# Eight batches through four transformer layers and a last attention stage: how the last stage is entered, and which engine rounds the gelu

### What does this kernel compute?

```
for i in range(4):                                   # L0: 8 batches, 256 x 256, 16 heads of 64
    h = _ln(x, ...);  x = _mha(self-attention) @ w_sa_o + b + x
    h = _ln(x, ...);  x = _mha(q from h, k and v from context) @ w_ca_o + b + x
    h = _ln(x, ln3_g[i], ln3_b[i])
    x = gelu(h @ w_ff1[i] + b_ff1[i], approximate=False) @ w_ff2[i] + b_ff2[i] + x
# L1: 8 heads of width 256, context of 77 rows and 192 columns
Q, K, V = x @ Wq, context @ Wk, context @ Wv
attn = softmax(where(mask, Q K^T / 16, -inf));  out = (attn V) @ Wo + x
return layernorm(out) * gamma + beta
```

### Which lines change?

- The meeting of the engines is gone. The first product unit waits for the counters of what it overwrites: the last gelus (`c_gl`) and the last residual addition (`c_xr`). The layer norm that stage C prepared for a batch after the last is gone with it.
- Two of the four Wk chunks are split inside the last FFN, half a chunk each in batches 2 to 5: high part on ACT, low part on POOL. Units 0 to 7 read Wk from W1's upper half.
- The other ten chunks have landing places and an order of their own (one chunk between single units, mostly); four of the low parts (Wo) are made by POOL, so VectorE makes six in the last stage where it made twelve. The first transposition of x goes behind unit 11.
- At the turn from the first half to the second, PE runs the first units of the second half between the parts of the first half's tail.
- In all four layers the rounding of gelu (`g_hi`) moves from VectorE (`tensor_copy`) to ACT, behind the gelu.

```diff
-        def barrier(eng, k):
-            eng.drain().then_inc(met, 1)
-            eng.wait_ge(met, 4 * k)
...
+        def wk_hi(act, i):
+            src, (hi, lo) = wk_half(i)
+            if i % 2 == 0:
+                act.wait_ge(f_in[i // 2], 16)
+            act.activation(hi, src, ACT.Copy).then_inc(k_hi, 1)
+        def wk_lo(pool, i):
+            src, (hi, lo) = wk_half(i)
+            pool.wait_ge(k_hi, i + 1)
+            pool.tensor_tensor(lo, src, f(hi), ALU.subtract).then_inc(k_lo, 1)
...
             act.activation(g_raw[m % 4], f1[m % 4][:, 0:S], ACT.Gelu, bias=pk[:, 8 + m:9 + m])\
                 .then_inc(c_gl, 1)
+            if m >= 4 or mode != "first":
+                act.wait_ge(c_f2, N(4))
+            else:
+                act.wait_ge(b_pv, a.own - 1 + m // 2)
+            act.wait_ge(c_gl, N(0))
+            act.activation(g_hi[m % 4], g_raw[m % 4], ACT.Copy).then_inc(c_gh, 1)
...
-            dve.tensor_copy(g_hi[m % 4], g_raw[m % 4]).then_inc(c_gh, 1)
...
-        FINAL_ORDER = ([("w", 0), ("w", 1), ("u", 0), ("u", 1), ("w", 2), ("u", 2), ("u", 3), ("w", 3), ("u", 4),
-                        ("u", 5), ("w", 4), ("w", 5), ("u", 6), ("u", 7), ("w", 6), ("w", 7), ("u", 8), ("u", 9),
-                        ("w", 8), ("w", 9), ("u", 10), ("u", 11), ("w", 10), ("w", 11)]
-                       + [("u", u) for u in range(12, 16)])
+        FINAL_ORDER = [("w", 2), ("u", 0), ("u", 1), ("w", 3), ("u", 2), ("w", 4), ("u", 3), ("w", 5), ("u", 4),
+                       ("u", 5), ("w", 6), ("u", 6), ("w", 7), ("u", 7), ("w", 8), ("u", 8), ("w", 9), ("u", 9),
+                       ("w", 10), ("u", 10), ("w", 11), ("u", 11), ("u", 12), ("u", 13), ("u", 14), ("u", 15)]
...
+        def by_pool(i):
+            return i >= 4 and i % 2 == 1
...
-            turn(0)
...
+                if u == 0:
+                    pe.wait_ge(w_lo, NSTREAM)
+                    pe.wait_ge(c_gl, L * QK_USES)
+                    pe.wait_ge(c_xr, L * B)
...
+                if u == 11:
+                    turn(0)
...
+                if hb == 0:
+                    for i in range(16):
+                        g_unit(0, i)
+                else:
+                    slot(4, 4, 0, "turn")
+                    for i in (0, 1):
+                        g_unit(1, i)
+                    slot(4, 4, 0, "out")
+                    for i in (2, 3):
+                        g_unit(1, i)
+                    slot(4, 4, 1, "out")
+                    for i in range(4, 16):
+                        g_unit(1, i)
```

More of the change, by code:

```diff
@@ L43 @@
 NSTREAM = NA_HIGH + L * PER_LAYER
-NCHUNK = NSTREAM + 12
+K_HALVES = (2, 3, 4, 5)
 CW = B * KP
@@ L169, in build @@
         setup_v = sem("setup_v")
-        met = sem("met")
+        k_hi = sem("k_hi")
+        k_lo = sem("k_lo")
+        f_wh = sem("f_wh")
+        f_wl = sem("f_wl")
+        f_wo = sem("f_wo")
         ln_st = sem("ln_st")
@@ L247, in build @@
         out_done = sem("out_done")
-        f_in = [sem(f"f_in{i}") for i in range(8)]
+        f_in = [sem(f"f_in{i}") for i in range(12)]
         fv_ab = sem("fv_ab")
@@ L430, in high_lo, with wk_half @@
                 last.then_inc(w_lo, 1)
+        def wk_half(i):
+            at = i % 2 * 512
+            to = 4096 + i * 512
+            return landing[i // 2][:, at:at + 512], cols(W1, to, to + 512)
+        def wk_hi(act, i):
[7 more added lines that the diff above has]
+            pool.tensor_tensor(lo, src, f(hi), ALU.subtract).then_inc(k_lo, 1)
         def low_half(i):
@@ L1161, in build, with c_ends @@
         f1 = [sc[0], sc[1], pt[0], pt[1]]
+        def c_ends(a, mode):
+            return a.l == L - 1 and mode == "last"
         def c_slot_pe(pe, a, m, mode, b0=None):
@@ L1205, in c_slot_pe @@
                 b_proj_pe(pe, b0, m, "tail")
-            if new and m == 4:
+            if new and m == 4 and not c_ends(a, mode):
                 ln_turn(pe, a.uses + 1, a.lns + 1)
@@ L1212, in c_slot_act @@
             act.wait_ge(c_f1, N(0))
-            if m == 7:
+            if m == 7 and not c_ends(a, mode):
                 ln_hi(act, a.uses + 1)
@@ L1224, in c_slot_act @@
                 low_hi(act, a.l + 1, m - 5)
[L1226 to L1232, removed]
-            dve.tensor_copy(g_hi[m % 4], g_raw[m % 4]).then_inc(c_gh, 1)
+            if new and a.l == L - 1 and m == 4 and a.b in K_HALVES:
+                wk_hi(act, K_HALVES.index(a.b))
         def c_norm_dve(dve, a, m, mode, b):
+            if c_ends(a, mode):
+                return
             if m == 1:
@@ L1248, in c_slot_dve @@
             if mode != "tail":
-                if m == 7:
+                if m == 7 and not c_ends(a, mode):
                     ln_lo(dve, a.lns + 1)
-                c_copy_dve(dve, a, m, mode)
                 c_norm_dve(dve, a, m, mode, b)
@@ L1259, in c_slot_pool @@
         def c_slot_pool(pool, a, m, mode, b):
-            if m == 2:
+            if m == 2 and not c_ends(a, mode):
                 ln_rstd(pool, a.lns + 1)
@@ L1269, in c_slot_pool @@
                 low_lo(pool, a.l + 1, m - 6)
+            if a.l == L - 1 and m == 4 and b in K_HALVES:
+                wk_lo(pool, K_HALVES.index(b))
         def b_batches(eng, stage, l, slot, begin):
@@ L1305, in build @@
         yout = otr
-        landing = [landed[:, 3 * CH:4 * CH], staged[:, :], prob[:, :, :].rearrange("p m n -> p (m n)"),
-                   *(landed[:, i * CH:(i + 1) * CH] for i in (0, 1, 2, 4, 5))]
-        NLAND = len(landing)
-        FINAL_ORDER = ([("w", 0), ("w", 1), ("u", 0), ("u", 1), ("w", 2), ("u", 2), ("u", 3), ("w", 3), ("u", 4),
-                        ("u", 5), ("w", 4), ("w", 5), ("u", 6), ("u", 7), ("w", 6), ("w", 7), ("u", 8), ("u", 9),
-                        ("w", 8), ("w", 9), ("u", 10), ("u", 11), ("w", 10), ("w", 11)]
-                       + [("u", u) for u in range(12, 16)])
+        lands = [landed[:, k * CH:(k + 1) * CH] for k in range(6)]
@@ new lines, in build @@
+        landing = [lands[3], lands[2], lands[0], lands[1], staged[:, :], lands[3], lands[2],
+                   prob[:, :, :].rearrange("p m n -> p (m n)"), lands[4], lands[5], lands[0], lands[1]]
+        first_land = [None, lands[4], lands[5], lands[3]]
+        FINAL_ORDER = [("w", 2), ("u", 0), ("u", 1), ("w", 3), ("u", 2), ("w", 4), ("u", 3), ("w", 5), ("u", 4),
+                       ("u", 5), ("w", 6), ("u", 6), ("w", 7), ("u", 7), ("w", 8), ("u", 8), ("w", 9), ("u", 9),
+                       ("w", 10), ("u", 10), ("w", 11), ("u", 11), ("u", 12), ("u", 13), ("u", 14), ("u", 15)]
@@ L1318, in span, with wk_sync @@
         def span(a, n):
             return slice(a, a + n) if isinstance(a, int) else bass.ds(a, n)
+        def wk_sync(sp):
+            sp.wait_ge(b_pv, L * QK_USES)
+            for i in range(4):
+                sp.dma_start(landing[i], wts[NSTREAM + i, :, :]).then_inc(f_in[i], 16)
         def final_sync(sp):
[L1322 to L1331, removed]
@@ L1332, in final_sync @@
-            sp.wait_ge(w_lo, NSTREAM + 10)
+            free = {4: (w_lo, NSTREAM), 5: (k_lo, 2), 6: (k_lo, 4), 7: (c_gw, L * QK_USES), 8: (c_f2, L * QK_USES),
+                    10: (f_wl, 1), 11: (f_wl, 2)}
+            for i in range(4, 12):
+                if i in free:
+                    sp.wait_ge(*free[i])
+                sp.dma_start(landing[i], wts[NSTREAM + i, :, :]).then_inc(f_in[i], 16)
+            sp.wait_ge(f_wl, 3)
             sp.dma_start(staged[:, 0:B * KC].bitcast(I32), mask.rearrange("b k -> (b k)").partition_broadcast(P))\
@@ L1356, in chunk_dst @@
         def chunk_dst(i):
+            if i < 4:
+                return cols(W1, 4096 + i * CH, 4096 + (i + 1) * CH)
             j = (i - 4) // 2
-            at = i * CH if i < 4 else (j * CH if i % 2 == 0 else 4096 + j * CH)
+            at = j * CH if i % 2 == 0 else 4096 + j * CH
             return cols(W0, at, at + CH)
+        def by_pool(i):
+            return i >= 4 and i % 2 == 1
         def g_dst(i):
@@ L1379, in halves @@
                         slot(t, b4, k, "steady")
-                for k in range(4):
-                    slot(4 * hb + 4, 4, k, "tail")
+            for k in range(4):
+                slot(8, 4, k, "tail")
         def final_pe(pe):
@@ L1392, in turn @@
                 last.then_inc(f_tt, 1)
-            turn(0)
+            own = [what[1] for what in FINAL_ORDER if what[0] == "w" and not by_pool(what[1])]
             for u in range(16):
                 h, second = u % 8, u // 8
-                pe.wait_ge(w_lo, NSTREAM + (4 + 2 * (h // 2) + 2 if second else h // 2 + 1))
+                if u == 0:
+                    pe.wait_ge(w_lo, NSTREAM)
+                    pe.wait_ge(c_gl, L * QK_USES)
+                    pe.wait_ge(c_xr, L * B)
+                if second:
+                    pe.wait_ge(f_wl, own.index(4 + 2 * (h // 2)) + 1)
+                    pe.wait_ge(f_wo, h // 2 + 1)
+                elif h < 4:
```

(97 more changed lines are left out.)

5 lines of the change are left out of this document (removed).

### What does the profiler show before the change?

How to read it: one execution, slowest core, us unless ns; L and a number is a source line. 1 busy time by engine, 2 the same in 40 slices (tenths; PEclk the granted TensorE clock), 3 DMA queues, 4 the chain that set the end, 5 groups by cost and what they waited for, 6 DMA issues and landing times.

```text
span 3204.8 us, 80365 instructions
## 1 busy us (share of the span) xinstructions
PE 3075.0 (96%) x25640; PEld 2903.9 (91%) x25640; DVE 2567.4 (80%) x6090; ACT 2385.3 (74%) x7928; POOL 2203.6 (69%) x2686
## 2 busy tenths in 40 slices
PE   7999999999999999999999999999999999999898
PEld 6888999998889899999888889999888889999786
DVE  6888888877888788877787878887778888887677
ACT  6778788845787788864778778873778778883555
POOL 6776767777777667777766767777767776777111
PEclk9999999999999999999999999999999999999999
DMA  2000011101000001101000001100100001110200
GB/s 99 21 7 13 7 31 32 32 23 39 21 13 7 13 18 37 32 22 39 28 7 13 13 13 31 38 21 28 39 14 13 7 15 29 32 33 28 80 14 14
DMA packets 94534, 81.15 MB, mean 25 GB/s; under 512 B 76864, under 2 KB 80960, under 8 KB 94272
## 3 DMA queue, kind: packets, MB, share of 16 engines
q1 hardware_dynamic: 92400, 76.23, 8.6%
q10 hardware_dynamic: 1872, 1.62, 0.2%
HBM read 55.26 MB, written 2.10 MB: 18 GB/s over the span
## 4 chain that ended last, share of the span: by engine, by line
PE 71%; ACT 10%; issue 7%; DVE 7%; POOL 3%; DMA 1%; ACTq 0%; POOLq 0%; DVEq 0%; SPq 0%
PE sc L556 7%; PE pj L265 6%; PE pt L539 5%; PE pj L266 5%; PE pj L267 4%; PE pv L265 4%; PE pv L267 3%; PE pv L266 3%; PE po L265 3%; PE pt L945 3%; PE po L266 3%; PE po L267 3%; PE pv L529 3%; PE sc L265 3%; PE sc L267 3%
## 5 line engine op out<-in xcount | busy, mean ns | idle before, releaser
L794 POOL TENSOR_TENSOR prob<-prob,rsum 128x512 f32<-128x512 f32 x512 | 535.5, 1046 | 375.9 <-DVE rsum L702 375.7
L636 ACT ACTIVATE prob<-sc,nmax 128x256 f32<-128x256 f32 x1024 | 477.2, 476 | 215.0 <-DVE nmax L697 214.8
L706 DVE TENSOR_TENSOR ptl<-pt,pth 128x512 fp32r<-128x512 f32 x512 | 352.7, 689 | 135.5 <-ACT pth L622 127.3
L783 POOL TENSOR_TENSOR otl<-otr,oth 128x256 fp32r<-128x256 f32 x512 | 378.3, 739 | 40.2
L697 DVE TENSOR_REDUCE nmax<-sc 128x2 f32<-128x512 f32 x512 | 351.1, 686 | 54.5 <-PE sc L556 47.0
L778 POOL TENSOR_TENSOR oth<-otr,ones 128x256 fp32r<-128x256 f32 x512 | 342.1, 668 | 50.8 <-DVE otr L716 48.7
L622 ACT ACTIVATE pth<-pt 128x512 fp32r<-128x512 f32 x512 | 306.6, 599 | 83.0 <-PE pt L539 75.3
L1029 ACT ACTIVATE prob<-sc,nmax 128x77 f32<-128x77 f32 x1024 | 318.5, 324 | 17.6 <-DVE nmax L1080 10.1
L265 PE MATMUL pj<-hTh,w0h 128*128 128x256 f32 x1024 | 316.2, 309 | 6.3 <-DVE hTl L372 3.4
L529 PE MATMUL pv<-pth,vhl 128*128 128x256 f32 x1024 | 302.1, 318 | 20.4 <-DVE otr L716 13.5
L539 PE MATMUL pt<-ident,prob 128*128 128x128 f32 x2048 | 310.8, 275 | 4.2 <-POOL prob L794 3.1
(11 more groups left out here) (283 smaller groups left out, 12242.4 us busy)
## 6 DMA issues: line engine op xcount, KB each, us to landing
staged<-in_wts SPq DMA_DIRECT2D x83, 512.0 KB, 3.6
kbk<-w0h SPq DMA_DIRECT2D x192, 39.0 KB, 2.0
kbk<-w0l SPq DMA_DIRECT2D x192, 39.0 KB, 2.0
landed<-in_wts SPq DMA_DIRECT2D x11, 512.0 KB, 6.4
kbk<-w1h SPq DMA_DIRECT2D x64, 39.0 KB, 2.0
kbk<-w1l SPq DMA_DIRECT2D x64, 39.0 KB, 2.0
out_y<-otr SPq DMA_DIRECT2D x8, 256.0 KB, 2.1
xres<-in_x SPq DMA_DIRECT2D x1, 1536.0 KB, 9.8
```

The lines of the kernel that those rows point to most:

```text
L636: last = act.activation(prob[:, j, q * S:(q + 1) * S], sc[j][:, q * S:(q + 1) * S], ACT.Exp, bias=nmax[:, j, q:q + 1], accum_out=psums[:, ...
L706: dve.tensor_tensor(ptl[:, j, :], pt[j][:, :], f(pth[:, j, :]), ALU.subtract).then_inc(a_pl, 1)
L783: pool.tensor_tensor(otl[:, m, :], otr[:, m, :], f(oth[:, m, :]), ALU.subtract)\
L794: pool.tensor_tensor(v, v, rsum[:, j, 0:2].unsqueeze(2).to_broadcast([P, 2, S]), ALU.mult).then_inc(a_nm, 1)
```

### How fast was the old version?

| | |
|---|---|
| median of 3 runs | 3206.99 us (3206.55 to 3207.39) |
| profiled execution | 3206.59 us, its span 3204.8 us |
| PE, DVE, ACT, POOL busy in the span | 96%, 80%, 74%, 69% |
| mean granted clock of TensorE | 0.995 of full speed |
| last FFN stage, 2880 to 2980 us: PE, DVE, ACT, POOL busy in one slice of 20 us (2920 to 2940) | 19.52, 13.76, 7.27, 14.96 us |
| PE's waits from 2860 to 2982 us, longest sums | DVE xres L769 1.6 us in 7; DVE hTl L372 1.1 us in 7; POOL otl L783 1.0 us; DVE otr L1116 0.9 us |
| unit evacuations 128x512 while the weights are multiplied | ACT 596 ns (L1346), DVE 687 ns (L1350) |
| gelu 128x256 on ACT (L1219), its rounding on DVE (L1233), the low part on POOL (L1257) | 470, 613, 761 ns |

### Did it help?

New time over old: 0.9948, so faster.

| | before | after |
|---|---|---|
| median | 3206.44 us, 6 runs (3204.17 to 3207.39) | 3189.49 us, 6 runs (3188.28 to 3190.58) |
| ratio | | 0.9948, 95% interval 0.9936 to 0.9961 |
| profiled execution, its span | 3206.59, 3204.8 us | 3189.41, 3187.6 us |
| DVE, ACT busy in the span | 2567.4, 2385.3 us | 2413.0, 2489.9 us |
| mean granted clock | 0.995 | 0.998 |

A forecast was written before the change was run, and what follows sets the result against it. TensorE (96% busy) was taken to bound the kernel, so gains come only where PE stands, waits or runs at the lower clock: 3207.0 - 10 - 1.5 - 0.6, about 3194.5 us, 3188 to 3201 in 8 of 10 cases.

The forecast's parts named there:

- The entry of the last stage: Last residual addition to first context unit: 35.6 us before the change, forecast to shrink by 10 us, low clock included.
- What PE has to do there: Between last FFN and first context units: 192 matmuls 23.0 us, transposition 0.6, residual addition and signal about 1.0; 24.6 us.
- ACT's work: Same stretch after the change: ten chunks of 1.05 us and sixteen times 0.6, with x 21.0 us, narrowly fitting under PE.
- the meeting of the engines: Ahead of the last stage's VectorE-bound stretch: said to empty PE; no separate size given.
- VectorE's load: Last FFN to first context units: twelve low parts and sixteen evacuations, 25.7 us, said to bound the stretch before the change.
- Relief of VectorE by POOL: Same stretch: VectorE left with 7.3 + 11.0 + 1.1 = 19.4 us, fitting narrowly under PE; POOL makes four low parts.
- narrowness: Same stretch: VectorE and ACT fit only narrowly under PE; 1 us lost to this and POOL's four low parts.
- Gelu's rounding on ACT: FFN and end of stage B: perhaps 0.5 us a layer returned by lighter VectorE, 0.5 lost to ACT's in-order waits; even.
- The layer norm that is left out: The vanished layer norm was forecast to give 0.6 us.
- The turn of the halves: PE at half clock for some 6.6 us, worth 3.3 us; filling the tail with units should keep 1.5 us.
- The strongest way to the other side: Turns from B to C and FFN slots: ACT's in-order wait losing 5 us a layer, ending near 3215 us; slower 0.03.

### Why was the prediction right, and where its reasons were not?

The forecast was 3194.5 us with a range of 3188 to 3201 (its terms add up to 3194.9); measured were 3189.49, near the lower end. The sum, term by term:

- **The entry of the last stage, forecast 10 us, measured 9.6.** From the last residual addition to the first context unit the kernel took 35.59 us and takes 26.00. This is the main cause of the outcome, 9.6 of 17.2 us in the traces. What PE has to do there was reckoned right: 192 matmuls at 0.12 us and one transposition behind one residual addition, 24.6 us. With POOL's low parts given to VectorE the entry took 24.73 us. The sum has a small slip without weight: ACT's work adds up to 20.7 us, not 21.0.
- **Part of that gain is only moved.** In the kernel before the first context unit waited for the last evacuation of the weight units, 1.50 us; the changed kernel's code has that wait no more, which the list of the change doesn't name. But VectorE still has two memsets and a masked copy to make between two evacuations, and PE, which now starts these units sooner, waits 1.18 us for it four units later. From the first context unit to the first scores the kernel takes 14.01 us instead of 12.64. Reckoned up to the first scores the entry gains 8.2 us, not 9.6.
- **Its reason was wrong in two points.** The forecast blamed the meeting of the engines for emptying PE. With the meeting put back the kernel took 3188.48 us and PE stood 1.01 us instead of 0.99. What emptied PE was the work in series ahead of the first unit: copy and transposition of x, its rounding, then the first chunk split by ACT and VectorE. With x first and the first splits late, the meeting left out, the first unit started 4.45 us behind the start of the residual addition (4.98 in the kernel before, 0.95 with the change), PE ran at 1.2 GHz again for 3.2 us, and the entry took 30.07 us: 4.1 of the 9.6 us. With only x first, or only the splits late, the entry was at most 1.1 us longer than with the change, and the clock stayed up.
- **The second point: VectorE's load did not bound the stretch.** The forecast set 25.7 us of work on VectorE as the bound. Between the first weight unit and the first context unit of the kernel before, VectorE was busy 23.0 of 30.6 us. With POOL's low parts given back to it, it was busy 21.3 of 23.8 us, and PE did not wait for it once. So the amount of VectorE's work was not the bound. The chain of waits points to the order: ACT and VectorE split two chunks in a row between units, and PE waits 1.15 us for the second; no run had the old order alone. The other 35.59 - 30.07 = 5.5 us of the entry are read from the traces, and no run isolates them: four later waits for low parts (1.15, 0.33, 0.56, 0.33 us) and the 1.50 us for the last evacuation are gone, the first unit starts 0.5 us sooner, and the stretch at half clock is 3.2 us instead of 4.9.
- **Relief of VectorE by POOL was counted as a gain and is a loss.** The sum gave VectorE 7.3 us of low parts in place of 14.6, at unchanged durations. With all ten of the stage's low parts on VectorE the entry took 24.73 us instead of 26.00 (the whole kernel 3187.76 us, a gain of 17.7 us in its own set instead of 17.0): beside POOL's low parts VectorE's instructions that read only SBUF took 2.03 us instead of 0.42 and 2.81 instead of 1.22. Its evacuations, one operand of which comes from PSUM, kept 0.68 us. ACT's 1.05 us did not change. The Trainium skill, "SBUF — State Buffer", section "Who interferes with whom", states this: the pair of ports that VectorE and GpSimd share is an exclusive lock, which whoever issues first holds for the whole instruction; a VectorE instruction with two SBUF inputs contends for it with a GpSimd instruction that reads SBUF, and so does a copy in a 2-port mode, while one with at most one SBUF input outside those modes does not. The trace agrees: 2.81 us is 1.73 until POOL ended and 1.08 behind it. The forecast left the lengthening out. It gave 1 us to narrowness and to POOL's low parts together, and that this came near the 1.3 us lost is luck.
- **Gelu's rounding on ACT, forecast even, was worth 4.5 us in its trace and 5.5 in the medians: the term that failed.** Alone in the kernel before it made 3199.88 us of 3205.41 (ratio 0.9981, 0.9972 to 0.9991). The price was judged rightly: PE's wait at the turn from B to C, where ACT waits in order, grew from 0.9 to 1.4 us a layer, the 0.5 us forecast. The gain was taken as 0.5 us a layer and is over 1.5: in each FFN PE works 98.1 to 98.5 of 102 us instead of 96.9 to 97.4, and the wait of 1.0 us a layer for stage B's last otl (a low part that POOL makes) is gone as well, which the forecast had not put down to VectorE since it stood in the list under POOL. VectorE's load in the FFN nearly halves (72.2 to 38.8 us). That is more than the work of the rounding: it took VectorE 0.28 us at its shortest and 0.61 on the mean, and the long ones ended 0.15 us behind an instruction of POOL that had begun before them, as VectorE's low parts above were held up. On ACT it took 0.42 us. The forecast had the mean before it and did not ask what made it long.
- **The layer norm that is left out, forecast 0.6 us, about 1.1 read from the traces**: from the load of gelu's table to the last gelu the last FFN takes 104.0 us, where the second takes 105.1 (2870.1 to 2974.1, 1392.1 to 1497.2 us), and where the last took 105.1 too with gelu's rounding alone on ACT. Before, both took 106.3. No run separates the layer norm from the Wk splits added to the same FFN.
- **The turn of the halves, forecast 1.5 us, measured 2.7 there** (19.32 to 16.64 us): 1.3 by mixing (17.93 with the turn as it was), 1.4 by the clock that stayed at full speed. The forecast took the half clock at 3.3 us; it cost only 1.4, since at full speed PE waits 1.39 us for VectorE. What kept the clock up is not the mixing and stays open.
- **The strongest way to the other side**, 5 us a layer lost to ACT's waiting in order, did not come: it costs 0.5.

Most of the 5 us between the forecast and the time are gelu's rounding.

### What carries over to other kernels?

Count what stands in series ahead of PE's first instruction of a stage, not who must meet whom: here a meeting of engines that all finish at once cost nothing measurable, and a copy, transposition, rounding and split in a row cost 4 us, the clock behind them included. When the busiest engine has many short waits for an engine that is busy 70% of the time, compare the shortest and the mean duration of that engine's small frequent instructions: here one took 0.28 us at its shortest and 0.61 on the mean beside GpSimd, and moving it to ScalarE returned over 1.5 us a layer of the 2.7 us of waits in view, three times what was forecast. Before low parts go to POOL, see what VectorE runs beside them: with both operands in SBUF it waited here, and the sharing gained nothing. Before a busy engine is called the bound of a stretch, look whether it idles there.

### What was not expected of the hardware?

- A low part of 128x1024 took POOL 2.42 us with little beside it, and VectorE's copy of 128x512 beside another one took 2.03 us for 0.42: in these rows VectorE is held until POOL's instruction ends.
- The rounding of gelu, a Copy between two Gelus on ACT, brought no further load of a table: four loads of 1.28 us ahead of the FFNs in the kernel before, four after. It takes 418 ns on ACT (128x256), more than the 280 ns of VectorE's shortest, and less than its mean of 613 beside POOL.
- The half clock at the turn of the halves covered 6.6 us with PE busy all the time, and yet cost only 1.4 us: at full speed PE then waits for VectorE.
